# Layer norm 2 statistics split at tile 8 between ScalarE and VectorE, and a new order of calls on five engines

### Which function is being tuned?

```python
# x: (4, 4096, 1024) float32; H = 16 heads, K = 31 taps, R = 64
# attention part: causal dynamic convolution on the normed x
n  = layernorm(x)
w  = softmax(einsum('btc,fc->btf', n, w_lin).reshape(B, T, H, K))  # over K
we[b,h,t,s] = w[b,t,h, s - t + 30]   if 0 <= s - t + 30 < 31 else 0
x  = x + einsum('bhts,bhsr->bhtr', we, heads(n))
# feed-forward part: ternary weight
delta = 0.7 * mean(abs(weight)); wt = +1 / 0 / -1 by weight > delta, < -delta
x  = x + (layernorm(x) @ (wt * alpha).T + bias)
```

### What was edited?

The set of tiles whose norm 2 statistics run on VectorE goes from 6 tiles to tiles 8 to 15, and the call lists of SyncE, GpSimd, VectorE, ScalarE and TensorE are put in a new order. No function's body changes. The parts of the lists spoken of below:

```diff
-    dve_tiles = (4, 6, 8, 10, 12, 14)
+    dve_tiles = (8, 9, 10, 11, 12, 13, 14, 15)
...
 SyncE
-        load_halo(); load_x(0); load_x(1); load_x(2); load_x(3); clear_prefix(); load_wl(0); load_wl(1)
-        load_wl(2); load_wl(3); load_x(4); load_x(5); load_x(6); load_wt(0); load_wt(1); load_wt(2)
-        load_wt(3); stage_write(0); load_x(7); half_shift(0); stage_write(1); stage_read(0)
+        load_halo(); load_x(0); load_x(1); load_x(2); load_wl(0); load_wl(1); load_wl(2); load_wl(3)
+        load_x(3); load_x(4); load_x(5); clear_prefix(); load_wt(0); load_x(6); load_wt(1); load_alpha()
+        load_wt(2); load_wt(3); stage_write(0); load_x(7); stage_read(0); stage_write(1); half_shift(0)
...
-        stage_write(10); half_shift(11); stage_write(11); stage_read(10); store(1); store(2)
-        stage_read(11); stage_write(12); half_shift(12); half_shift(13); stage_read(12); store(3)
+        stage_write(11); stage_read(10); store(1); stage_read(11); half_shift(11); stage_write(12)
+        store(2); stage_read(12); half_shift(12); stage_write(13); stage_read(13); half_shift(13)
...
 GpSimd
-        ln1(0); ln1(1); ln1(2); ln1(3); ln1(4); ln1(5); ln1(6); weights_mul(0); clear_bands()
-        weights_mul(1); ln1(7); weights_mul(2); negate_alpha(); ln1(8); weights_mul(3); ln1(9)
+        clear_bands(); ln1(0); ln1(1); ln1(2); ln1(3); ln1(4); ln1(5); ln1(6); weights_mul(0)
+        negate_alpha(); ln1(7); weights_mul(1); weights_mul(2); ln1(8); weights_mul(3); weights_mul(4)
...
 VectorE
-        less_max(1); abs_sum(2); row_sums(1); row_max(2); reciprocals(1); less_max(2); abs_sum(4)
-        abs_sum(6); row_max(3); abs_total(); less_max(3); row_sums(2); delta(); stats1(8); row_sums(3)
-        ternary(0); reciprocals(2); row_max(4); reciprocals(3); aggr1(8); less_max(4); ternary(1)
+        row_sums(1); aggr1(7); row_max(2); less_max(2); abs_sum(2); row_sums(2); reciprocals(1)
+        row_max(3); reciprocals(2); less_max(3); abs_sum(4); abs_sum(6); row_max(4); abs_total()
+        row_sums(3); delta(); stats1(8); less_max(4); aggr1(8); reciprocals(3); ternary(0); ternary(1)
...
-        row_max(12); stats2(6); aggr2(6); mean2(7); less_max(12); residual(8); out_half(4, 1)
-        row_max(13); stats2(8); aggr2(8); less_max(13); row_sums(12); reciprocals(12); out_half(5, 0)
+        residual_sum(7); mean2(7); out_half(4, 0); reciprocals(11); row_sums(12); row_max(13)
+        less_max(13); reciprocals(12); out_half(4, 1); residual(8); row_max(14); stats2(8); aggr2(8)
...
 ScalarE (squares2(9), (11), (13), (15) are gone, (4), (6) are new)
-        norm1(0); norm1(1); evac_t1(0); preload(); cast(1); cast(3); cast(5); cast(7); norm1(2)
+        preload(); norm1(0); norm_halo(); cast(1); evac_t1(0); norm1(1); evac_t1(1); cast(3); cast(5)
...
 TensorE
-        project(2); transposes1(4); project(3); transposes1(5); abs_across(); project(4)
+        project(2); transposes1(4); project(3); transposes1(5); project(4); abs_across(); transposes1(6)
...
-        band_transposes(11, 0); aggregate(10); feed_forward(6, 1); band_transposes(11, 1); project(15)
-        band_transposes(12, 0); feed_forward(7, 0); band_transposes(12, 1); aggregate(11)
+        band_transposes(11, 0); feed_forward(6, 0); band_transposes(11, 1); feed_forward(6, 1)
+        band_transposes(12, 0); feed_forward(7, 0); aggregate(11); band_transposes(12, 1)
...
```

More of the change, by code:

```diff
@@ L270, in _ @@
-        store(4); stage_write(13); stage_read(13); stage_write(14); store(5); stage_read(14)
-        stage_write(15); half_shift(14); stage_read(15); store(6); store(7); store(8); store(9)
-        store(10); half_shift(15); store(11); store(12); store(13); store(14); store(15)
+        load_halo(); load_x(0); load_x(1); load_x(2); load_wl(0); load_wl(1); load_wl(2); load_wl(3)
+        load_x(3); load_x(4); load_x(5); clear_prefix(); load_wt(0); load_x(6); load_wt(1); load_alpha()
+        load_wt(2); load_wt(3); stage_write(0); load_x(7); stage_read(0); stage_write(1); half_shift(0)
@@ new lines, in _ @@
+        stage_write(2); stage_read(1); load_x(8); load_x(9); stage_write(3); stage_read(2)
+        half_shift(1); stage_read(3); stage_write(4); load_x(10); half_shift(2); load_bias()
+        stage_read(4); half_shift(3); stage_write(5); load_x(11); half_shift(4); stage_read(5)
+        load_x(12); load_x(13); load_x(14); stage_write(6); half_shift(5); half_shift(6); stage_write(7)
+        stage_read(6); load_x(15); stage_read(7); stage_write(8); stage_read(8); half_shift(7); store(0)
+        stage_write(9); half_shift(8); half_shift(9); stage_read(9); stage_write(10); half_shift(10)
@@ L273, in _ @@
+        stage_write(11); stage_read(10); store(1); stage_read(11); half_shift(11); stage_write(12)
+        store(2); stage_read(12); half_shift(12); stage_write(13); stage_read(13); half_shift(13)
+        half_shift(14); stage_write(14); store(3); stage_read(14); store(4); stage_write(15)
+        half_shift(15); stage_read(15); store(5); store(6); store(7); store(8); store(9); store(10)
+        store(11); store(12); store(13); store(14); store(15)
         for q in range(4):
@@ L347, in negate_alpha @@
             gpsimd.drain()
-        ln1(0); ln1(1); ln1(2); ln1(3); ln1(4); ln1(5); ln1(6); weights_mul(0); clear_bands()
-        weights_mul(1); ln1(7); weights_mul(2); negate_alpha(); ln1(8); weights_mul(3); ln1(9)
[L351 to L357, removed]
+        clear_bands(); ln1(0); ln1(1); ln1(2); ln1(3); ln1(4); ln1(5); ln1(6); weights_mul(0)
+        negate_alpha(); ln1(7); weights_mul(1); weights_mul(2); ln1(8); weights_mul(3); weights_mul(4)
+        ln2_sum(0); ln1(9); ln1(10); weights_mul(5); ln2_sum(1); bias_add(0); bias_add(1); ln1(11)
+        ln2_sum(2); weights_mul(6); ln1(12); weights_mul(7); ln2_sum(3); ln1(13); bias_add(2)
+        weights_mul(8); ln1(14); ln2_sum(4); bias_add(3); ln2_sum(5); weights_mul(9); ln1(15)
+        weights_mul(10); bias_add(4); ln1(16); weights_mul(11); ln2_sum(6); ln2_sum(7); bias_add(5)
+        weights_mul(12); ln2(8); weights_mul(13); bias_add(6); ln2(9); bias_add(7); bias_add(8)
+        bias_add(9); weights_mul(14); ln2(10); ln2(11); weights_mul(15); ln2(12); bias_add(10)
+        bias_add(11); bias_add(12); ln2(13); ln2(14); bias_add(13); ln2(15); bias_add(14); bias_add(15)
         gpsimd.wait_ge(s_out, 2 * NT)
@@ L461, in ternary @@
                                         ALU.is_gt, ALU.min).then_inc(s_tern, 1)
-        stats1(0); aggr1(0); stats1(1); stats1(2); aggr1(1); stats1(3); aggr1(2); stats1(4); cast(0)
-        cast(2); cast(4); aggr1(3); cast(6); aggr1(4); stats1(5); row_max(0); aggr1(5); stats1(6)
-        less_max(0); aggr1(6); row_sums(0); stats1(7); reciprocals(0); abs_sum(0); row_max(1); aggr1(7)
-        less_max(1); abs_sum(2); row_sums(1); row_max(2); reciprocals(1); less_max(2); abs_sum(4)
-        abs_sum(6); row_max(3); abs_total(); less_max(3); row_sums(2); delta(); stats1(8); row_sums(3)
@@ L479, in _ @@
-        residual_sum(7); row_sums(11); aggr1(16); out_half(4, 0); reciprocals(10); reciprocals(11)
-        row_max(12); stats2(6); aggr2(6); mean2(7); less_max(12); residual(8); out_half(4, 1)
-        row_max(13); stats2(8); aggr2(8); less_max(13); row_sums(12); reciprocals(12); out_half(5, 0)
-        residual_sum(9); row_max(14); less_max(14); row_sums(13); out_half(5, 1); mean2(9); row_sums(14)
-        out_half(6, 0); out_half(6, 1); reciprocals(13); residual(10); reciprocals(14); stats2(10)
@@ L484, in _ @@
[L484 to L488, removed]
@@ L489, in _ @@
-        out_half(14, 0); out_half(14, 1); out_half(15, 0); out_half(15, 1)
+        stats1(0); aggr1(0); stats1(1); stats1(2); aggr1(1); aggr1(2); stats1(3); cast(0); cast(2)
+        cast(4); aggr1(3); cast(6); stats1(4); row_max(0); aggr1(4); less_max(0); stats1(5); stats1(6)
+        row_max(1); row_sums(0); aggr1(5); aggr1(6); less_max(1); abs_sum(0); reciprocals(0); stats1(7)
+        row_sums(1); aggr1(7); row_max(2); less_max(2); abs_sum(2); row_sums(2); reciprocals(1)
+        row_max(3); reciprocals(2); less_max(3); abs_sum(4); abs_sum(6); row_max(4); abs_total()
@@ new lines, in _ @@
+        row_sums(3); delta(); stats1(8); less_max(4); aggr1(8); reciprocals(3); ternary(0); ternary(1)
+        ternary(2); ternary(3); row_sums(4); row_max(5); residual_sum(0); reciprocals(4); mean2(0)
+        less_max(5); stats1(9); stats1(10); row_max(6); aggr1(9); aggr1(10); less_max(6)
+        residual_sum(1); row_sums(5); ternary(4); row_max(7); reciprocals(5); mean2(1); less_max(7)
+        ternary(5); ternary(6); ternary(7); row_max(8); residual_sum(2); stats1(11); mean2(2); aggr1(11)
@@ new lines, in _ @@
+        less_max(8); out_half(0, 0); out_half(0, 1); row_sums(6); stats1(12); reciprocals(6); row_max(9)
+        residual_sum(3); mean2(3); row_sums(7); aggr1(12); less_max(9); reciprocals(7); out_half(1, 0)
+        residual_sum(4); out_half(1, 1); stats1(13); aggr1(13); row_sums(8); row_max(10); mean2(4)
```

(89 more changed lines are left out.)

2 lines of the change are left out of this document (removed).

### What did one profiled run look like?

The page is one execution under the profiler, slowest core; times in us unless marked ns, Lnnn a source line. Parts: engine busy times, 40 slices in busy tenths (PEclk is TensorE's granted clock), DMA queues, the critical chain, the costliest instruction groups (busy, mean ns, idle before and its releaser), DMA issues.

```text
span 174.6 us, 4012 instructions; the slowest of 8 cores (169.7 to 174.6 us)
## 1 busy us (share of the span) xinstructions
PE 133.4 (76%) x1139; PEld 80.2 (46%) x1154; DVE 126.1 (72%) x219; ACT 108.6 (62%) x155; POOL 106.8 (61%) x159
## 2 busy tenths in 40 slices
PE   0004728548749979799999999999976999999980
PEld 0003223323614655455666656567554555665530
DVE  1464289959998899998988998796977243584330
ACT  0029585869889994577699638984561668417400
POOL 6222445630673757699797988695788196837900
PEclk9999965996996999999999999999996999999998
DMA  4999999975586797526937267777727575422333
GB/s 114 218 307 306 348 351 330 333 292 124 167 239 218 183 233 274 144 67 148 271 98 211 87 196 194 246 177 139 285 44 213 147 289 214 154 120 119 123 122 124
DMA packets 13976, 34.78 MB, mean 199 GB/s; under 512 B 2594, under 2 KB 4130, under 8 KB 13442
## 3 DMA queue, kind: packets, MB, share of 16 engines
q1 hardware_dynamic: 13954, 34.52, 65.2%
HBM read 19.46 MB, written 10.98 MB: 174 GB/s over the span
## 4 chain that ended last, share of the span: by engine, by line
PE 36%; DMA 30%; SPq 12%; issue 7%; DVE 4%; POOLq 3%; POOL 3%; ACT 1%; DVEq 0%; ACTq 0%
PE ps_ff L667 21%; DMA xs<-wt 16%; DMA stage<-wn 9%; DMA bn<-stage 6%; PE ps_bt L627 5%; PE ps_wp L615 4%; SPq L251 4%; PE ps_t L653 3%; SPq L195 3%; POOL wn L328 3%; PE ps_pa L643 2%; SPq L198 1%; DVE sums L423 1%; SPq L202 1%; PE ps_t L602 1%
## 5 line engine op out<-in xcount | busy, mean ns | idle before, releaser
L667 PE MATMUL ps_ff<-wtern,xn2T 128*128 128x512 bf16 x241 | 57.0, 382 | 1.2 <-issue 0.4
L338 POOL TENSOR_TENSOR xs<-xs,biasb 128x1024 f32<-128x1024 f32 x16 | 37.7, 2369 | 2.1 <-DMA biasb<-bias 2.1
L615 PE MATMUL ps_wp<-wlb,xnT 128*128 128x496 bf16 x128 | 35.2, 425 | 3.4 <-DVE lg L415 2.8
L434 DVE TENSOR_TENSOR xs<-ps_ff,xs 128x512 f32<-128x512 f32 x32 | 21.8, 684 | 21.3 <-PE ps_ff L667 21.3
L667 PEld LDWEIGHTS ps_ff<-wtern,xn2T 128*128 128x128 bf16 x256 | 25.0, 99 | 25.7 <-issue 1.0
L328 POOL TENSOR_TENSOR wn<-ex,recs 128x496 bf16<-128x496 f32 x16 | 19.8, 1241 | 18.1 <-DVE recs L429 18.1
L525 ACT COPY bts<-ps_bt 128x512 f32<-128x512 f32 x32 | 18.7, 585 | 16.5 <-PE ps_bt L627 16.5
L602 PE MATMUL ps_t<-ident,xn 128*128 128x128 f32 x64 | 11.3, 305 | 22.4 <-ACT xn L503 17.4
L627 PE MATMUL ps_bt<-ident,bnz 128*128 128x128 f32 x128 | 20.8, 286 | 4.8 <-DMA bn<-stage 3.8
L615 PEld LDWEIGHTS ps_wp<-wlb,xnT 128*128 128x128 bf16 x128 | 13.5, 108 | 18.9 <-issue 10.4
L627 PEld LDWEIGHTS ps_bt<-ident,bnz 128*128 128x128 f32 x128 | 18.1, 192 | 8.6 <-issue 6.5
(11 more groups left out here) (56 smaller groups left out, 202.6 us busy)
## 6 DMA issues: line engine op xcount, KB each, us to landing
xs<-x SPq DMA_DIRECT2D x16, 512.0 KB, 6.6
out<-xs SPq DMA_DIRECT2D x16, 512.0 KB, 3.4
xs<-wt SPq DMA_DIRECT2D x4, 1024.0 KB, 23.1
bn<-stage SPq DMA_DIRECT2D x64, 64.0 KB, 2.4
xhs<-xn SPq DMA_DIRECT2D x31, 128.0 KB, 3.7
wlf<-wl SPq DMA_DIRECT2D x4, 496.0 KB, 12.6
stage<-wn SPq DMA_DIRECT2D x12, 124.0 KB, 2.0
stage<-wn SPq DMA_DIRECT2D x4, 260.0 KB, 4.7
```

Of the source, the lines that this page charges most:

```text
L338: gpsimd.tensor_tensor(xs_t(i), xs_t(i), biasb[:], ALU.add).then_inc(s_ba, 1)
L434: vector.tensor_tensor(xs_t(i, 512 * hf, 512), ps_ff[hf][:], xs_t(i, 512 * hf, 512), ALU.add).then_inc(s_out, 1)
L615: mm = tensor.matmul(ps_wp[:, 0:F], xnT[:, at:at + 255:2], wlb[:, cc * F:(cc + 1) * F], start=(cc == 0), stop=(cc == NC8 - 1))
L667: mm = tensor.matmul(ps_ff[hf][:], xn2T[:, at:at + 255:2], wtern[:, cc * C + 512 * hf:cc * C + 512 * hf + 512], start=(cc == 0), stop=(cc ...
```

### What were the times without the change?

| | before |
|---|---|
| median of runs | 176.73 us |
| profiled execution, its own time | 176.11 us |
| its span (slowest core, core 4) | 174.6 us |
| spans of the 8 cores | 169.7 to 174.6 us |
| PE / DVE / ACT / POOL busy | 133.4 / 126.1 / 108.6 / 106.8 us |
| DMA moved | 34.78 MB, mean 199 GB/s |

### What was expected?

The prediction took TensorE to bound the kernel from about 60 us on, with only its idle time and lower clock to win. Sum: 176.7 - 2 - 2 + 1 = 173.7 us, range 169.5 to 178.5 us.

### What happened to the run time?

| | before | after |
|---|---|---|
| median of runs | 177.2 us (10 runs) | 170.12 us (11 runs) |
| profiled execution, its own time | 176.11 us | 169.22 us |
| spans of the 8 cores | 169.7 to 174.6 us | 163.9 to 167.6 us |
| PE / DVE / ACT / POOL busy, slowest core | 133.4 / 126.1 / 108.6 / 106.8 us | 134.2 / 127.8 / 105.8 / 106.5 us |

The account below looks back on a forecast made before the run.

Parts of the forecast that it names:

- TensorE bounds the kernel and loses no work; the gain must come from its idle time: From about 60 us on TensorE bounds; call order can win only its idle time and the lower clock around it.
- The start up to 37 us stays, since the loads keep their bytes: Start of the kernel: the loads ending near 37 us keep their bytes, so no change was expected up to there.
- 2 us in 40 to 60 us, by an earlier projection 4 and less on VectorE ahead of the ternary threshold: Projection 4 and tile 2's sums and reciprocals go ahead of the delta, band clear leaves: 2 of 4.7 us idle won.
- 2 us at 130 us, because the sums of a late tile stand earlier: Stall for tile 12's softmax weights: sums one output half earlier, 1.7 us; with the clock kept up, 2 us off.
- The write of tile 4 that took 7.02 us: Slower case: an early stage write waits or collides like one of 7.02 us; TensorE stops 4 to 5 us, about 181 us.
- three stretches: Most TensorE idle time: 2.0 us in 40 to 50, 2.7 in 50 to 60, 2.5 in 130 to 140 us; clock 0.83.
- The split is worth nearly nothing on the path by itself: Statistics move: ScalarE loses four 1.15 us square passes, gets two; VectorE gets 2.8 us, nearly none on the end's path.
- 1 us for new stops: New stops of unstated location, at places that fitted before, may cost 1 us.
- -2, -2 and +1: The summed terms: 2 us off at the 130 us stall, 2 us off in 40 to 60 us, 1 us added for new stops.

### Why was the prediction right in direction and half in size?

The main cause of the outcome: TensorE, which bounds the kernel, no longer stops for data that ScalarE, VectorE and the DMA queue deliver late. From the start of the first feed-forward product, where it has the same work left in both kernels, it needs 97.8 us instead of 102.0 (means of eight cores). Half of the 6.2 us hangs on one tile: with the softmax weights of tile 4 put back late, the changed kernel took 173.34 us, 2.9 us more by the ratios, and TensorE again waited 2.8 us for that band. Another 1.4 us lie ahead of that product; the lead there begins, by the traces, with a copy on ScalarE that now comes earlier. And the order was tied to the new split: with the old split in the new order the kernel took 176.0 us, no gain at all, and with two square passes in other slots 179.52 us.

Point by point:

- **TensorE bounds the kernel and loses no work; the gain must come from its idle time.** Right. Its busy time is 134.2 us against 133.4, and on the slowest core it is busy without a break from 70 us to its last matmul.
- **The start up to 37 us stays, since the loads keep their bytes.** This step failed. The loads weren't what TensorE waited for: on the slowest core it stood 3.73 us before 25 us for a copy that ScalarE's old list put behind four casts and three norms. With that copy directly behind its norm, projection 4 starts at 36.4 us instead of 39.5 in the mean; no run moved the copy alone.
- **2 us in 40 to 60 us, by an earlier projection 4 and less on VectorE ahead of the ternary threshold.** The place was wrong. TensorE's busy time there is 14.9 us against 14.8 in the mean of eight cores; the lead of 3 us was won before 40 us and only kept. At the first feed-forward 1.4 us of it are left in the mean (0.4 us between the two slowest cores). That it is a gain is shown by ten kernels together: the six with the new order up to that point reach it at 65.0 us in the mean, the four with the old one at 67.4 us. That it comes near the 2 us taken off is luck.
- **2 us at 130 us, because the sums of a late tile stand earlier.** The mechanism was right, the place not quite, and the size only for one core. It was tile 13, not 12, and its sums weren't late: its reciprocals stood behind an output half that waited for TensorE. On the slowest core that wait was 2.29 us, with a granted clock of 0.83 in 130 to 140 us; in the mean of the eight it was 0.7 us. With the new order up to the first feed-forward and the old one behind it, the kernel took 173.68 us, and the late waits were back. By the ratios that is 3.7 us behind the changed kernel, of which 1.2 us lie in the late part of the profiled executions; 1.8 us lie ahead of it, where the calls are the same, and stay unexplained.
- **The missing term.** The write of tile 4 that took 7.02 us was named as the way in which things could go wrong; that it was already making TensorE wait in the kernel before (1.1 us on the slowest core, 2.2 us in the mean) wasn't seen. The prediction looked for idle time on the slowest core in three stretches and left out 70 to 80 us, where this one lies; the other cores would have shown it as the largest behind the first feed-forward.
- **The split is worth nearly nothing on the path by itself.** It cost some: alone in the old order the kernel was 1.4% slower (178.25 us). And yet this is where the reasoning failed most, for the prediction added the terms as though each stood alone. Without the split, in the slots tried, the new order has GpSimd stand 3.85 us for one square pass, which makes the next tile's norm factors late, and has ScalarE stand 3.1 and 2.0 us for GpSimd right where TensorE wants copies from it; TensorE waits 3.6 us more than with the split. Split and order are worth 6.2 us together and nothing, or less, one by one.
- **1 us for new stops.** About right, ahead of the first feed-forward: near 61 us TensorE waits 2.2 us for shifted copies and copied bands, against 1.2 us before. Behind it no such price was paid: all waits there are 0.6 us now, against 3.6.

So -2, -2 and +1 stood where the runs show 3 us before 40 us of which half was lost again, none in 40 to 60 us, some 3 us for tile 4 with its clock and the rest for the late order, on condition of the split; how the rest divides isn't shown. With 170.12 us the time came out at the low end of the stated range (169.5 to 178.5 us).

What a wait costs beyond itself is in the clock. With tile 4 late, four band transposes took 1.09 us directly behind a wait of 2.7 us; without a wait four of them take 0.60 to 0.71 us, and the granted clock of 66 to 80 us was 0.76 against 1.00, a mixture of the two levels 1.2 and 2.4 GHz. The Trainium skill, page "TensorE: Matmul & The Clock Gate", section "What's actually happening", says that the array's clock is set by how busy the engine was recently; the trace agrees. Not every such wait had this price: in the kernel before, one core waited 2.85 us for tile 4's band and its granted clock stayed at 1.00.

Why tile 4's write took 7.02 us in the kernel before where the twelve of its size took 2.0 us in the median: two loads of 512 KB each had been issued in the microsecond ahead of it, and shifted copies right behind. The Trainium skill, page "DMA: Bandwidth & Descriptors", section "Issuing engines are not separate DMA queues", has transfers run on the same 16 engines and interleave, whoever issued them. The trace fits that, but no run here separates the loads from the copies; with tile 4 late in the changed kernel, its write took 5.95 us with one load issued 3 us ahead of it and shifted copies right behind.

### What carries over to other kernels?

In a kernel of fixed call lists, put milestones on the bounding engine: points at which it has done the same calls in both versions. The time before, between and behind them says at once which part of a reordering counts; do it for every core, since the slowest one has its own waits. Look at each wait of the bounding engine back to the call that could have been issued, and ask what stands ahead of it in its list: a reciprocal of 0.24 us behind an output half, a write behind two loads. And don't add up the parts of a joint change of order and of work: test each in the other's presence, for here neither was worth anything alone.

### What did the runs show that was not expected?

- Up to the first feed-forward the same calls came to the same point at 64.9 and at 66.7 us (means of eight cores) in two kernels that differ only behind it, and over all executions the mean spans of the two differ by 3.3 us. Why the later order is felt there stays open; an effect of under 2 us at that point takes more than one pair of profiles.
- In the kernel before, moving one tile's five calls early removed its wait on all eight cores and 3.3 us of TensorE's time behind the milestone, but the kernel gained only 0.8% (0.1 to 1.5%); in its profile the first feed-forward came 1.7 us later.
- In the new order with the old split, moving the square passes of tiles 11 and 13 each behind one copy of 0.56 us, so that the copies came sooner, made the kernel 2.2% slower than before instead of equal to it: in a full list, the call that gives way matters as much as the one that is helped.
